# A cross network on one core: GpSimd's fold moved to VectorE, wider adds, and gathers spread over six slots

### What is the reference?

```python
e = jnp.stack([tbl_f[ids[:, f]] for f in range(39)], axis=1)      # 512 x 39 x 16
x0 = xk = e
for W in (f0, f1, f2):                                            # (39*39, 128), (128*39, 128), (128*39, 128)
    z = jnp.einsum('bfd,bgd->bfgd', x0, xk).reshape(b, f * g, d)
    xk = jnp.einsum('bpd,pm->bmd', z, W)
    outs.append(xk)
z = jnp.sum(jnp.concatenate(outs, axis=1), axis=-1)               # 512 x 384
h = jnp.maximum(jnp.concatenate([z, dense_ctx], axis=1) @ W_top1 + b_top1, 0.0)
h = jnp.maximum(h @ W_top2 + b_top2, 0.0)
y = h @ W_top3
```

### What was edited?

GpSimd no longer folds its accumulator. At the end of a tile VectorE adds the whole `acc_g` to `acc_v` (512 wide), and the two halvings that follow are VectorE's too, the last of them writing `x2`; they stand in the next tile. A product is added to `acc_v` in one operation of 512 (384 for the last chunk), where there were two. The eight gathers of a step stood in four of six slots, all for two steps ahead (three, one, three, one); now all six slots have one or two: gathers 4 to 7 for two steps ahead, then 0 to 3 for three steps ahead.

```diff
 PRODUCTS_TO = [sum(k != MULT_V for k in KIND[:c + 1]) for c in range(Y_CHUNKS)]
-V_STEPS = [chunk_fields(c) if KIND[c] == MULT_V else 2 if KIND[c] == ADD_V else 0
+V_STEPS = [chunk_fields(c) if KIND[c] == MULT_V else 1 if KIND[c] == ADD_V else 0
            for c in range(Y_CHUNKS)]
...
 G_OPS_TO = [sum(k == ADD_G for k in KIND[:c + 1]) for c in range(Y_CHUNKS)]
-G_OPS = G_OPS_TO[-1] + 1
+G_OPS = G_OPS_TO[-1]
...
 PAIR_BUFS = 3
-GATHERS_AT = [(0, 1, 2), (3,), (4, 5, 6), (7,), (), ()]
+GATHERS_BEGUN = 4
+GATHERS_AT = [(4, 5), (6,), (7,), (0,), (1, 2), (3,)]
 AT_FOLD, AT_X2 = 2, 3
...
         g_op = sem("g_op")
-        acc_g_ready = sem("acc_g_ready")
         ones_set = sem("ones_set")
...
-        def run_steps(engine, step):
+        def run_steps(engine, step, last_pairs=1):
...
             step(1, 1, 0)
-            with engine.Fori(1, STEPS // 2 - 1) as k:
+            with engine.Fori(1, STEPS // 2 - last_pairs) as k:
                 step(k * 2, 0, k)
                 step(k * 2 + 1, 1, k)
-            step(STEPS - 2, 0, STEPS // 2 - 1)
-            step(STEPS - 1, 1, STEPS // 2 - 1)
+            for s in range(STEPS - 2 * last_pairs, STEPS):
+                step(s, s % 2, s // 2)
...
-            def fold(s, par, t):
-
-                n, tp = s * GROUPS + t, (par * GROUPS + t) % 2
-                gp.wait_ge(g_op, n * G_OPS + G_OPS - 1)
-                nc.gpsimd.tensor_tensor(acc_g[:, tp, 0:2 * CROSS], acc_g[:, tp, 0:2 * CROSS],
-                                        acc_g[:, tp, 2 * CROSS:4 * CROSS], ALU.add).then_inc(g_op, 1)
-                gp.wait_ge(g_op, n * G_OPS + G_OPS)
-                nc.gpsimd.tensor_tensor(acc_g[:, tp, 0:CROSS], acc_g[:, tp, 0:CROSS],
-                                        acc_g[:, tp, CROSS:2 * CROSS], ALU.add).then_inc(acc_g_ready, 1)
-
             def step(s, par, pair):
...
-                ahead = has(s, 2)
-                if ahead:
-                    take_rows(s + 2, par, pair + 1)
                 for t in range(tiles_of(s)):
...
                     for i, c in enumerate(c for c in range(Y_CHUNKS) if KIND[c] == ADD_G):
-                        if ahead and i < 2 and GATHERS_AT[t * 2 + i]:
-                            gather(s + 2, par, pair + 1, GATHERS_AT[t * 2 + i])
+                        if i < 2:
+                            at = t * 2 + i
+                            if GATHERS_AT[at][0] >= GATHERS_BEGUN:
+                                if has(s, 2):
+                                    gather(s + 2, par, pair + 1, GATHERS_AT[at])
+                            elif has(s, 3):
+                                if GATHERS_AT[at][0] == 0:
+                                    take_rows(s + 3, 1 - par, pair + 1 + par)
+                                gather(s + 3, 1 - par, pair + 1 + par, GATHERS_AT[at])
                         add(s, par, t, c)
-                    fold(s, par, t)
...
             gather(1, 1, 0, range(SPT))
+            take_rows(2, 0, 1)
+            gather(2, 0, 1, range(GATHERS_BEGUN))
             gp.wait_ge(mask_loaded, 16)
             gp.wait_ge(ones_set, 1)
-            run_steps(gp, step)
+            run_steps(gp, step, 2)
...
                     return 0
-                done = lane + 1 if KIND[before] == MULT_V else lane // 2 + 1
+                done = lane + 1 if KIND[before] == MULT_V else 1
                 return V_OPS_TO[before] - V_STEPS[before] + done
...
                     dve.wait_ge(prod_ready, n * PRODUCTS + PRODUCTS_TO[c])
-                    for begin in (0, 2):
-                        end = min(begin + 2, chunk_fields(c))
-                        lanes = slice(begin * CROSS, end * CROSS)
-                        dve.wait_ge(v_op, n * V_OPS + steps_on(end - 1, c))
-                        nc.vector.tensor_tensor(acc_v[:, tp, lanes], acc_v[:, tp, lanes],
-                                                prod[:, SLOT[c], lanes], ALU.add).then_inc(v_op, 1)
+                    lanes = slice(0, chunk_fields(c) * CROSS)
+                    dve.wait_ge(v_op, n * V_OPS + steps_on(chunk_fields(c) - 1, c))
+                    nc.vector.tensor_tensor(acc_v[:, tp, lanes], acc_v[:, tp, lanes],
+                                            prod[:, SLOT[c], lanes], ALU.add).then_inc(v_op, 1)
+
+            def merge(n, tp):
+
+                dve.wait_ge(v_op, (n + 1) * V_OPS)
+                dve.wait_ge(g_op, (n + 1) * G_OPS)
+                nc.vector.tensor_tensor(acc_v[:, tp, :], acc_v[:, tp, :], acc_g[:, tp, :],
+                                        ALU.add).then_inc(folded, 1)
...
-                dve.wait_ge(v_op, (n + 1) * V_OPS)
+                dve.wait_ge(folded, n * 2 + 1)
                 nc.vector.tensor_tensor(acc_v[:, tp, 0:2 * CROSS], acc_v[:, tp, 0:2 * CROSS],
...
-            def fold_again(n, tp):
-
-                dve.wait_ge(folded, n * 2 + 1)
-                nc.vector.tensor_tensor(acc_v[:, tp, 0:CROSS], acc_v[:, tp, 0:CROSS],
-                                        acc_v[:, tp, CROSS:2 * CROSS], ALU.add).then_inc(folded, 1)
-
             def make_x2(n, tp):
...
                 dve.wait_ge(folded, n * 2 + 2)
-                dve.wait_ge(acc_g_ready, n + 1)
                 wait(dve, s_made, n - 1)
-                nc.vector.tensor_tensor(x2[:, tp, :], acc_v[:, tp, 0:CROSS], acc_g[:, tp, 0:CROSS],
-                                        ALU.add).then_inc(x2_ready, 1)
+                nc.vector.tensor_tensor(x2[:, tp, :], acc_v[:, tp, 0:CROSS],
+                                        acc_v[:, tp, CROSS:2 * CROSS], ALU.add).then_inc(x2_ready, 1)
...
                         if c == AT_FOLD and (t or not isinstance(s, int) or s):
-                            fold_again(n - 1, before)
+                            fold(n - 1, before)
                         if c == AT_X2 and (t or not isinstance(s, int) or s):
...
                                 sum_x1(s + 1, 1 - par)
-                    fold(n, (par * GROUPS + t) % 2)
+                    merge(n, (par * GROUPS + t) % 2)
...
-            fold_again(TILES - 1, (TILES - 1) % 2)
+            fold(TILES - 1, (TILES - 1) % 2)
             make_x2(TILES - 1, (TILES - 1) % 2)
```

### Where does the old version spend its time?

How to read it: one execution, slowest core, us unless ns; L and a number is a source line. 1 busy time by engine, 2 the same in 40 slices (tenths; PEclk the granted TensorE clock), 3 DMA queues, 4 the chain that set the end, 5 groups by cost and what they waited for, 6 DMA issues and landing times.

```text
span 728.3 us, 13595 instructions
## 1 busy us (share of the span) xinstructions
PE 654.8 (90%) x2599; PEld 479.2 (66%) x2599; DVE 652.8 (90%) x1591; ACT 548.2 (75%) x1895; POOL 546.2 (75%) x536
## 2 busy tenths in 40 slices
PE   0879989998989998998998998999799999999998
PEld 0657766766766765776676676677577667776663
DVE  3278999999999899899999989989989998899792
ACT  3069777886977977888797797787688778698781
POOL 6656987887698798688788879869868886765530
PEclk9999999999999999999999999999999999999999
DMA  5342021120211202202012020220211202101200
GB/s 198 111 141 86 5 86 48 43 87 6 82 23 66 85 3 86 86 3 86 23 65 83 6 85 7 81 85 3 86 53 35 86 8 81 57 30 56 86 0 1
DMA packets 18455, 42.66 MB, mean 59 GB/s; under 512 B 5581, under 2 KB 14454, under 8 KB 15851
## 3 DMA queue, kind: packets, MB, share of 16 engines
q1 hardware_dynamic: 12804, 41.10, 16.3%
q0 software_dynamic: 5632, 1.35, 2.0%
HBM read 40.42 MB, written 2.00 MB: 58 GB/s over the span
## 4 chain that ended last, share of the span: by engine, by line
PE 40%; POOL 17%; issue 15%; DVE 13%; DMA 9%; ACT 4%; SPq 1%; DVEq 1%; POOLq 0%; ACTq 0%
PE y_ps L698 9%; PE y_ps L699 9%; PE y_ps L700 9%; POOL gathered L349 8%; PE x_ps L686 6%; DMA x_shifted<-x_scratch 6%; POOL acc_g L370 6%; DVE acc_v L576 4%; ACT prod L460 3%; DVE acc_v L585 3%; DVE s_lo L651 3%; PE s_ps L708 2%; DMA gathered<-in_table,rows_now 2%; POOL acc_g L377 2%; DVE pairs L539 1%
## 5 line engine op out<-in xcount | busy, mean ns | idle before, releaser
L460 ACT ACTIVATE prod<-y_ps,x_rows 128x128 f32<-128x128 f32 x1216 | 338.6, 385 | 72.6 <-PE y_ps L700 58.9
L698 PE MATMUL y_ps<-w_hi,x_hi 128*128 128x512 f32 (+1 forms) x640 | 312.3, 488 | 25.5 <-DVE acc_v L576 20.1
L699 PE MATMUL y_ps<-w_lo,x_hi 128*128 128x512 f32 (+1 forms) x640 | 251.2, 392 | 0.0
L700 PE MATMUL y_ps<-w_hi,x_lo 128*128 128x512 f32 (+1 forms) x640 | 250.5, 391 | 0.0
L349 POOL DMA_INDIRECT gathered<-in_table,rows_now x176 | 213.9, 1215 | 46.6 <-issue 43.9
L585 DVE TENSOR_TENSOR acc_v<-acc_v,prod 128x256 f32<-128x256 f32 (+1 forms) x384 | 219.8, 611 | 23.0 <-ACT prod L460 21.9
L370 POOL TENSOR_TENSOR acc_g<-acc_g,prod 128x512 f32<-128x512 f32 x128 | 174.7, 1365 | 81.3 <-ACT prod L460 78.8
L576 DVE SCALAR_TENSOR_TENSOR acc_v<-y_ps,x_rows,acc_v 128x128 f32<-128x128 f32 x768 | 214.1, 337 | 2.1 <-PE y_ps L700 2.1
L698 PEld LDWEIGHTS y_ps<-w_hi,x_hi 128*128 128x128 f32 x640 | 121.4, 190 | 85.6 <-DVE acc_v L576 43.1
L699 PEld LDWEIGHTS y_ps<-w_lo,x_hi 128*128 128x128 f32 x640 | 122.1, 191 | 38.9 <-issue 0.7
L700 PEld LDWEIGHTS y_ps<-w_hi,x_lo 128*128 128x128 f32 x640 | 121.5, 190 | 26.0
(11 more groups left out here) (68 smaller groups left out, 352.1 us busy)
## 6 DMA issues: line engine op xcount, KB each, us to landing
x_shifted<-x_scratch SPq DMA_DIRECT2D x21, 1228.5 KB
x_rep<-x_scratch SPq DMA_DIRECT2D x22, 175.5 KB
gathered<-in_table,rows_now POOLq DMA_INDIRECT x176
S<-in_w SPq DMA_DIRECT2D x3, 832.0 KB, 9.1
w_raw<-in_w SPq DMA_DIRECT2D x1, 1344.0 KB, 8.6
x_scratch<-gathered SPq DMA_DIRECT2D x22, 58.5 KB
wt_sb<-in_wt SPq DMA_DIRECT2D x1, 768.0 KB, 8.2
w_raw<-in_w SPq DMA_DIRECT2D x1, 768.0 KB, 4.9
```

Of the source, the lines that this page charges most:

```text
L460: last = nc.scalar.activation(into[:, i * CROSS:(i + 1) * CROSS], y_bank(c)[:, i * CROSS:(i + 1) * CROSS], ACT.Copy, scale=x0_rows[:, par, ...
L698: mm(y, hi, w1_hi[:, w], start=True, stop=False)
L699: mm(y, hi, w1_lo[:, w], start=False, stop=False)
L700: mm(y, lo, w1_hi[:, w], start=False, stop=True).then_inc(y_for_vector if KIND[c] == MULT_V else y_for_scalar, 1)
```

### What were the times without the change?

| | before |
|---|---|
| time, median of 3 runs (lowest to highest) | 737.4 us (736.7 to 743.51) |
| profiled execution: its time; its span | 730.63 us; 728.3 us |
| TensorE matmul busy | 654.8 us (90%) |
| VectorE busy | 652.8 us (90%) |
| ScalarE busy | 548.2 us (75%) |
| GpSimd busy | 546.2 us (75%) |
| VectorE adds of products, L585, x384 | 219.8 us, mean 611 ns |
| VectorE first fold, L591, 256 wide, x64 | 51.6 us, mean 807 ns |
| VectorE second fold, L597, and x2, L605, 128 wide, x64 each | means 282 and 424 ns |
| GpSimd folds, L377 and L380, x64 each | means 806 and 484 ns |
| GpSimd adds, L370, x128 | 174.7 us, mean 1365 ns |
| GpSimd gathers, L349, x176 | 213.9 us, mean 1215 ns |
| chain of waits, by engine | TensorE 40%, GpSimd 17%, issue 15%, VectorE 13%, DMA 9%, ScalarE 4% |
| busy in the stretch 300 to 450 us | TensorE 140.12, VectorE 143.69, ScalarE 121.97, GpSimd 122.75 |

### What did the forecast say?

TensorE and the passing of sums between ScalarE, GpSimd and VectorE were taken to bound the tile loop by turns; 0.55 us a tile back over 64 tiles is 35 us, 737.4 less 35 about 702 us, range 684 to 726.

### Did it help?

Change in run time: -6.0%.

The changed kernel takes 692.1 us (median of four runs, 690.5 to 701.7) against 737.1 us before (median of four, 730.6 to 743.5). The ratio is 0.940, 95% interval 0.936 to 0.944: 6.0% faster. The profiled execution took 690.5 us, its span is 688.6 us; the span before was 728.3, so the two traces differ by 39.7 us.

The account below looks back on a forecast made before the run.

Parts of the forecast that it names:

- The ceiling: Tile loop: TensorE's own work is about 9.0 us of a 9.93 us tile, so at most 0.9 us, 59 us in all.
- 0.55 of the 0.9 us: Tile loop: the part of TensorE's 0.9 us a tile expected to come back, 35 us over 64 tiles.
- The mechanism: VectorE's adds and folds are held by GpSimd's; six additions in place of nine and no GpSimd folds cut the stalls.
- The size of the holds: VectorE loses about 0.3 us on each of nine additions a tile, some 2.7 us, falling to about 1.5 us.
- VectorE falls below TensorE: VectorE loses some 0.8 us of its 9.5 us a tile, net of the merge, and falls below TensorE's 9.0.
- The wider adds and the gathers' spread: VectorE makes six additions a tile of nine; gathers go from 4, 4, 0 to 3, 2, 3, evening GpSimd's load.
- The feared ending: VectorE's merge waits for GpSimd's last add behind gathers, freeing TensorE's banks 0.25 us a tile later: 753 us; slower, chance 0.08.

### Why was the prediction right in its time, and what in it missed?

**The measured outcome and its cause.** The change made the kernel 6.0% faster, 737.1 to 692.1 us. The main cause is that GpSimd folds nothing any more: with GpSimd's folds gone and VectorE's merge in, and everything else as before, the kernel took 697.4 us, 0.941 of before, where the full change gives 0.940. It is enough by itself, but not the only way: with the folds left on GpSimd, the wider adds and the spread gathers together gave 698.9 us (0.952). What the folds cost the changed kernel was not their result and not their time on GpSimd, but that they held up VectorE's additions from SBUF. With two such folds put back on a buffer that nobody reads, 1.70 us of GpSimd a tile, the changed kernel took 711.9 us, 20 us more; with two memsets in their place, 1.05 us a tile, which read nothing from SBUF, 687.6 us. VectorE's additions that fell within the unused 256-wide fold were all held, 38 of 38, and those beside the memsets alone never, 0 of 41.

**The ceiling.** The prediction put TensorE's own time in a tile at 9.0 us of 9.93, so 59 us at most to be freed. An undisturbed step of the changed kernel takes 26.69 us, 8.90 us a tile, and the mean after is 9.32. The saving was 0.61 us a tile where 0.55 was forecast: 45 us by the medians against a forecast of 35, and 702 us forecast against 692. That 0.55 of the 0.9 us would come back was a guess that no row gave, and that it came so near is in part luck: two misses, told below, went opposite ways.

**The mechanism** was as told in the main: VectorE's additions wait for GpSimd's, and fewer additions on either side shorten that. Two things were not in it. A gather keeps GpSimd about 1.0 us, and yet it held none of VectorE's additions unless another GpSimd operation on SBUF operands followed within 0.04 us. And VectorE holds GpSimd as well: GpSimd's adds took 1.58 us on the mean after, 1.37 before and 1.26 at the shortest. The Trainium skill (SBUF — State Buffer, "Who interferes with whom") states that a VectorE instruction with two SBUF inputs contends with a GpSimd instruction that reads SBUF, not with one that only writes it. By that rule the memsets should cost nothing, and the trace agrees: the 640-wide memset took 631 to 638 ns in all 64 tiles, and the kernel was no slower. The same section says that a VectorE instruction with at most one SBUF input, outside the modes that use both ports, does not contend with GpSimd. The multiply-adds read one tensor from PSUM and one from SBUF, beside a column of scales, and took 331 to 353 ns in all 768 cases, so the trace agrees if the column does not count.

**The size of the holds was wrong.** The prediction took 0.3 us lost on each of nine additions a tile, 2.7 us, falling to 1.5. Measured against what each width takes alone, those additions and the pair multiplications together lost 142 us before and 97 us after, or 2.23 and 1.51 us a tile; the additions without the pair multiplications 1.88 and 1.11. The step that failed is the price of an addition left alone: 0.61 us was read as two 256-wide additions, so 0.305 us each. That row of the timeline before, at 339.83, merges one of 256 and one of 128 columns, which overlap by 0.07 us:

```profile
L585 DVE TENSOR_TENSOR acc_v<-acc_v,prod 128x256 f32<-128x256 f32 x1 | 0.4, 407 | 0.0
...
L585 DVE TENSOR_TENSOR acc_v<-acc_v,prod 128x128 f32<-128x128 f32 x1 | 0.3, 277 | 0.0
```

They were not free of GpSimd either: a gather began at 339.94 and ran 1.22 us beside them. With 0.41 us as its price, a 256-wide addition of a product, 0.586 us on the mean, loses 0.18 us and not 0.3. Nor did all nine lose alike: the 128-wide addition of a product (0.737 us on the mean) lost 0.46 us, and VectorE's second fold, at its own 0.28 us, nothing. The Trainium skill (VectorE: DVE Perf Modes, "The TRN2 errata — SBUF-src ops pay a fixed extra latency per instruction") gives (N + 151)/0.96 ns for an fp32 tensor_tensor of N columns. By it an estimate for 256 columns is 424 ns and for 512 columns 691; here the medians after were 414 ns for the 256-wide fold and 693 for the merge, so the trace agrees within 3%.

**"VectorE falls below TensorE" did not happen.** Its busy time was to fall by 0.8 us of 9.5 a tile. It fell by 31.0 us in all, 0.48 a tile, and between 300 and 450 us of the changed kernel VectorE is busy 146.7 of 150 us, 98%; TensorE's modelled busy time there is 146.9. The time still came down as far as forecast and further. Of the 39.7 us by which the span fell, 31.0 are VectorE's busy time and some 9 its waits, for which the forecast had no term: span less VectorE's busy time went from 75.5 to 66.8 us.

**The wider adds and the gathers' spread** were counted in as parts of the gain. Alone they gave little: the kernel before with the wide adds only took 731.2 us (0.987), with the gathers' spread only 738.1 us (0.996, interval 0.992 to 1.000). The wide adds took 41 us off VectorE's busy time, but 37 us of that became other time, with VectorE's wait for the shifted rows up from 16.8 to 38.4 us, because GpSimd gathered late; with the gathers spread as well that wait was 18.4 us. The spread alone left VectorE held (137 us of 142). Taken together without the merge they give much: the changed kernel with only the folds back on GpSimd took 698.9 us (0.952). So the parts overlap: undoing any one of the three costs 3 to 7 us of the 45 by the medians, 6 to 9 by the ratios. Putting the folds back costs so little because it also takes 26 us of own work off VectorE; without that relief, as unused work, they cost 20 us. The merge is the one that is enough by itself.

**The feared ending** was that the merge would wait for GpSimd's last add, at 753 us. The idle time before all 64 merges is 4.9 us, 0.08 us each.

**Left open:** how much of what the merge gives alone, with the gathers in bursts, is held time and how much earlier gathers. The accounts point to held time (50 us less held, the wait for shifted rows about the same at 15.7 us), but GpSimd's share of the chain of waits fell too, from 17% to 2%, and the pair with folds and memsets was run only on the changed kernel. With the gathers spread and the adds narrow, GpSimd has 1% of the chain with and without the merge, and the merge still brings the time from 738.1 to 695.0 us (0.996 to 0.948 of before). So there it is not earlier gathers; how much of it is TensorE's granted clock, 0.968 without the merge and 0.995 with it, was not separated.

### What carries over to other kernels?

Where VectorE adds two operands from SBUF and GpSimd adds from SBUF beside it, they hold each other up, and an addition on GpSimd costs VectorE time too: moving 1.29 us a tile of small folds from GpSimd to a VectorE that was 96% busy shortened the kernel by 6%, though it gave VectorE some 26 us more work of its own. To price such a move, compare each operation's mean with the shortest of its own shape, not with rows that merge overlapping ones. A row of several operations shows the shape of only one of them. And try each part of a change alone as well as undone: here undoing made the merge look worth 7 us, and alone it was worth 44.

### What did the runs show of the hardware that was not expected?

A gather, an indirect DMA that keeps GpSimd about 1.0 us, does not hold VectorE's additions by itself. In the kernel after, 108 VectorE operations on two SBUF operands would in their shortest time have run wholly within a gather. Of these, 84 took that time within 0.02 us. The other 24 took 1.54 to 1.83 us longer, and in every one of them a GpSimd operation on SBUF operands began at most 0.04 us behind the gather. In the traces of all ten kernels it is 1345 of 1479, and the 134 others all had such an operation close behind; why some with one close behind were not held stays open.

GpSimd is held as well. In the kernel after, 93 VectorE operations would in their shortest time have run wholly within one of GpSimd's adds. Of these, 18 were held, and 75 took their own time while the GpSimd add was the long one, 1.89 to 2.77 us against 1.27 at the shortest. The one at 218.68 us, of 2.59 us, waited through four VectorE operations that followed without a pause. Summed, GpSimd's adds were held 14 us before and 40 us after, so a part of the waiting moved from VectorE to GpSimd.

With the gathers' spread alone, TensorE's granted clock was 0.93 in many stretches of 24 us. In the one from 224 to 248 us the timeline of TensorE shows what went before:

```profile
232.19 0.40 PE L707 MATMUL y_ps<-w_hi,x_lo 128*128 128x512 f32 x1
...
234.43 0.50 PE L705 MATMUL y_ps<-w_hi,x_hi 128*128 128x512 f32 x1 [1.83 <-DVE acc_v L583]
...
237.23 0.63 PE L706 MATMUL y_ps<-w_lo,x_hi 128*128 128x512 f32 x1
...
237.66 0.63 PE L707 MATMUL y_ps<-w_hi,x_lo 128*128 128x512 f32 x1
...
238.40 0.39 PE L706 MATMUL y_ps<-w_lo,x_hi 128*128 128x512 f32 x1
...
238.63 0.39 PE L707 MATMUL y_ps<-w_hi,x_lo 128*128 128x512 f32 x1
```

After 1.83 us idle for VectorE the matmuls come 0.43 us apart (237.23 to 237.66) where they come 0.23 apart at the end (238.40 to 238.63): the lower of the clock's two levels, 1.2 instead of 2.4 GHz, for some microseconds. In the whole span 0.968 was granted against 0.991 before, which over 735.6 us is 17 us of full clock, so it may hide a part of what the spread saves; that was not tried. In the changed kernel 0.995 was granted.
